# Storing each batch pair's intermediate result with one 128-row transfer instead of two 64-row transfers

**Trace summary.** The page is one execution under the profiler, slowest core; times in us unless marked ns, Lnnn a source line. Parts: engine busy times, 40 slices in busy tenths (PEclk is TensorE's granted clock), DMA queues, the critical chain, the costliest instruction groups (busy, mean ns, idle before and its releaser), DMA issues.

```text
span 697.2 us, 13027 instructions
## 1 busy us (share of the span) xinstructions
PE 621.3 (89%) x4614; PEld 379.4 (54%) x4615; DVE 458.9 (66%) x620; ACT 375.0 (54%) x513; POOL 103.9 (15%) x103
## 2 busy tenths in 40 slices
PE   0789776978988999299999999999999999999996
PEld 0223222324322232167777777777777777777774
DVE  3587749784777886146666666666666666666664
ACT  2589976967767786034444444444444444444442
POOL 2990099960200000000000000000000000000000
PEclk9999979999999999779999999999999999999998
DMA  5598958886899997848999999999999999999982
GB/s 132 189 266 274 313 161 232 255 261 198 232 308 312 308 324 256 313 166 273 298 293 311 301 298 293 308 303 299 300 295 307 300 300 310 297 302 293 311 213 121
DMA packets 64879, 188.73 MB, mean 271 GB/s; under 512 B 10377, under 2 KB 15441, under 8 KB 64849
## 3 DMA queue, kind: packets, MB, share of 16 engines
q1 hardware_dynamic: 64448, 188.25, 85.1%
q10 hardware_dynamic: 400, 0.10, 0.1%
HBM read 118.43 MB, written 67.80 MB: 267 GB/s over the span
## 4 chain that ended last, share of the span: by engine, by line
PE 71%; DMA 10%; DVE 8%; SPq 6%; issue 2%; ACT 2%; DVEq 0%; ACTq 0%
PE psum L983 48%; PE psum L965 8%; PE psum L918 8%; DMA x_scratch<-xt 6%; PE psum L906 6%; DVE xs L764 4%; DVE xt L772 2%; SPq L293 2%; SPq L308 2%; SPq L288 1%; DMA len_i<-in_itok_B_dram 1%; DMA k_bounce<-k_raw 1%; PE psum L928 1%; DMA xt<-in_x_dram 1%; SPq L300 1%
## 5 line engine op out<-in xcount | busy, mean ns | idle before, releaser
L983 PE MATMUL psum<-toep,xs 128*128 128x256 f16 (+3 forms) x2688 | 346.6, 289 | 0.0
L983 PEld LDWEIGHTS psum<-toep,xs 128*128 128x128 f16 x2688 | 247.5, 98 | 88.2 <-issue 2.0
L648 ACT ACTIVATE xs<-psum 128x512 f16<-128x512 f32 x128 | 76.9, 601 | 194.8 <-PE psum L965 194.8
L604 ACT ACTIVATE hid<-psum,bias_all 128x1024 f32<-128x1024 f32 x128 | 135.6, 1109 | 55.6 <-PE psum L908 54.9
L832 DVE SCALAR_TENSOR_TENSOR xs<-psum,xs 128x512 f16<-128x512 f32 x128 | 87.8, 686 | 102.7 <-ACT hid L652 102.7
L918 PE MATMUL psum<-hid,w_sb 128*64 128x512 f32 x512 | 126.4, 612 | 9.3 <-DVE xt L772 4.1
L906 PE MATMUL psum<-xs,w_tab 64*128 64x512 f16 x384 | 98.6, 393 | 34.4 <-DVE xs L764 17.6
L772 DVE SCALAR_TENSOR_TENSOR xt<-psum,b_col,xt 128x1024 f32<-128x1024 f32 x64 | 82.0, 1281 | 69.9 <-PE psum L918 69.9
L764 DVE SCALAR_TENSOR_TENSOR xs<-xt,channel_scale,xs 128x1024 f16<-128x1024 f32 x64 | 107.6, 1683 | 2.0 <-ACT xs L588 2.0
L908 PE MATMUL psum<-xs,w_second 64*128 64x512 f16 x384 | 98.7, 393 | 0.0
L906 PEld LDWEIGHTS psum<-xs,w_tab 64*128 x384 | 32.0, 96 | 119.1 <-issue 90.9
(11 more groups left out here) (109 smaller groups left out, 199.5 us busy)
## 6 DMA issues: line engine op xcount, KB each, us to landing
toep<-k_halves SPq DMA_DIRECT2D x64, 768.0 KB, 7.3
xt<-in_x_dram SPq DMA_DIRECT2D x64, 512.0 KB, 5.2
x_scratch<-xt SPq DMA_DIRECT2D x128, 256.0 KB, 4.0
xt<-x_scratch SPq DMA_DIRECT2D x64, 512.0 KB, 5.7
out_dram<-xt SPq DMA_DIRECT2D x64, 512.0 KB, 3.8
w_second<-w_tab SPq DMA_DIRECT2D x64, 32.0 KB, 4.6
ws_raw<-in_L_cond_W_sess_dram SPq DMA_DIRECT2D x1, 256.0 KB, 8.0
k_bounce<-k_raw SPq DMA_DIRECT2D x1, 256.0 KB, 5.3
```

The source lines that it names most:

```text
L604: nc.scalar.activation(hid[:, s % 2, j, :], flat(hid_banks(s, j)), ACT.Gelu, bias=bias_all[:, bass.ds(2 * p + j, 1)], scale=UNSCALE).then_ ...
L648: nc.scalar.activation(u_hi[:, s % 2, q * (NB // 2):(q + 1) * (NB // 2), :].rearrange("p k b -> p (k b)"), turn_bank(q), ACT.Copy, scale=S ...
L983: ins = M(out_cols, stationary[u], table(half, begin, begin + width), start=start and n == 0, stop=stop and n == 2)
```

**Timings so far.**

| | us |
|---|---|
| median of 3 runs | 694.65 (694.43 to 696.57) |
| the profiled execution | 699.32 |
| its span | 697.2 |
| TensorE matmul busy | 621.3 (89%) |
| VectorE busy | 458.9 (66%) |
| ScalarE busy | 375.0 (54%) |
| DMA queue of SyncE | 85.1% of 16 engines |

**Computes.**

```python
# per batch b, channels c, times t; W, b_ picked by session id
xm  = x * (c < channel_count[b])
h   = gelu(einsum('bct,bch->bht', xm, W_sess[sid]) + b_sess[sid])    # 128 hidden
out = (einsum('bht,hs->bst', h, W2) + b2) * (t < seq_len[b])
x   = x + out
# K: 64 filters of 1,024 taps, from log_dt, C, A
y   = irfft(rfft(x, 2048) * rfft(K, 2048))[..., :1024] + x * D
x   = x + y * (t < conv_len[b])
```

**Modification.** The two stores of a pair (channels of one batch each, 64 rows of 4 KB) become one transfer. Its DRAM side is written as batch of the pair (2), channel (64), time (1,024), its on-chip side as 128 partitions by 1,024. Both move the same bytes to the same addresses. One increment of 16 takes the place of two on the slot's semaphore, and the waits on it count by 16.

```diff
             def store_x1(p, slot):
 
-                for j in range(2):
-                    sp.dma_start(x1_dram[:, bass.ds(2 * p + j, 1), :].rearrange("c b t -> (c b) t"),
-                                 xt[j * H:(j + 1) * H, slot, :]).then_inc(x1_stored[slot], 16)
+                sp.dma_start(x1_dram[:, bass.ds(2 * p, 2), :].rearrange("c j t -> j c t"),
+                             xt[:, slot, :]).then_inc(x1_stored[slot], 16)
...
-                            sp.wait_ge(x1_stored[nxt], 32 * (i + (1 if s > 0 else 0)))
+                            sp.wait_ge(x1_stored[nxt], 16 * (i + (1 if s > 0 else 0)))
...
-                sp.wait_ge(x1_stored[s], 32 * STEPS)
+                sp.wait_ge(x1_stored[s], 16 * STEPS)
```

**After the run.** The edit cost 68.2% of the run time.

The changed kernel takes 1,169.2 us (median of 4 runs, 1,168.9 to 1,169.8) against 694.8 us: 1.682 times as long, 95% interval 1.678 to 1.685. That is 474 us more.

The account below looks back on a forecast made before the run. Two DMA engines carrying each store were taken to bound stage 1: 29 + 751 + 8 = 788 us, 497 us later than before. About 15 us more for handoffs gave 1,207 us in total, range 1,150 to 1,360.

Parts of the forecast that it names:

- two of the sixteen DMA engines carry each store: Stage 1's stores: the destination leads with size 2, so 2 of 16 engines were assumed to carry each store.
- what one of the two engines moves, 290 KB: Stage 1, per pair: 256 KB of store, 32 KB of load and 2 KB of second-half weights, 297,000 bytes.
- The rate of one engine: Stage 1: 405 GB/s over 16 engines, 25.3 each, so a pair takes 11.7 us and 64 pairs 751 us.
- The slow end of the range: Stage 1 at 20.7 GB/s an engine, as in the mixed stretch: 14.3 us a pair, total about 1,360 us.
- the 15 us added for handoffs: Around the convolution kernel's bounce: about 15 us more for handoffs, giving 1,207 us.
- stage 2 begin near 788 us: End of stage 1: 29 + 751 + 8 = 788 us in place of 291, 497 us later.
- Compute hides behind the stores: Stage 1: compute and issue hide behind the two engines' transfers; no time was added for them.
- The other side: Stage 1: rows spread over all 16 engines and the saved issue shortens SyncE's chain, about 691 us; chance of faster 0.06.

**Why the prediction was right.**

1. **Main cause: two of the sixteen DMA engines carry each store.** The forecast assumed it from the destination's pattern, which leads with the batch of the pair, size 2, ahead of the 64 channels. That held, and it cost 474 us. While the changed kernel only stores, the busy share of the 16 engines is 0.13, or 2/16, at 53 GB/s. With a single transfer to the same 128 rows, but the channel leading (and so the rows of a pair at each other's places), the kernel took 689.5 us in place of 1,169.2. With single transfers led by 4, 8 and 16 batches, rows again at other places, it took 869.4, 764.0 and 697.3 us, and the queue's packets grew by 64 for each engine more: 62,528 for 2, then 62,656, 62,912 and 63,424. The Trainium skill, DMA: Bandwidth & Descriptors, section "Why a DMA increments its semaphore by 16 and not by 1", states that the engine count is the largest up to 16 that divides the slowest dimension of both sides; the shares agree, 0.13 for a leading size of 2 and 0.27 for 4.

2. **Bytes, not rows or transfers.** The forecast priced a pair by what one of the two engines moves, 290 KB. With only half of each pair's bytes in the batch-led form, its row count unchanged and the other half in two transfers of 64 rows, each of the two engines moves 178 KB for a pair. The kernel took 903.7 us, and its batch-led stores were 7.2 us apart, against 11.3 us in the steady part of the changed kernel.

3. **The rate of one engine was set a little low.** The forecast took 25.3 GB/s from a short stretch of the kernel before that ran at 405 GB/s, and hence 11.7 us for a pair and 751 us for 64. One engine moved 26.5 GB/s, so a pair takes 297,000 / 26,500 = 11.2 us; the timeline shows 11.3. Over 64 pairs the term was too large by some 30 us, the larger part of the 38 us by which 1,207 lies above 1,169. The slow end of the range took 20.7 GB/s for an engine, from a stretch of the kernel before in which loads and stores overlap. It did not apply with two engines on a store; with eight engines, at 20.1 GB/s for a busy one, it would have.

4. **Of the 15 us added for handoffs about 8 were there, and an overcount of 10 us hid them.** In the changed kernel one pair took 15.9 us from load to load around the bounce of the convolution kernel and one 14.9 us around the storing of its halves, against 11.3 for a steady pair: about 8 us together. On the other hand, the forecast charged all 64 pairs with a load, but eight loads and their weights are issued before the first store. Their share of one engine, 8 x 34 KB, is about 10 us at 26.5 GB/s. Before the 15 us were added, the forecast had stage 2 begin near 788 us, where 763.0 was measured: there the 8 us left out and the 10 us too many nearly cancel, which is luck, and the rate of point 3 is what remains. The 15 us on top make up the rest of the 38. (The slow end of the range, 1,360 us, was added up without them.)

5. **Compute hides behind the stores, as forecast.** TensorE's granted clock was 0.68 to 0.76 in the 70 to 100 us windows of the changed stage 1, between its levels of 1.2 and 2.4 GHz, after gaps in its work, and the mean hidden-layer matmul took 544 ns in place of 393. Hardly any of it is on the chain that ended last, where two groups of stage 1's matmuls have 1% each: SyncE waited for VectorE's result for 16 us in all, and for stores 498 us before its loads. Stage 2 is the same length within 1 us.

6. **The other side.** The forecast gave 691 us if all engines shared the rows, as the saved issue would shorten SyncE's chain. The channel-led transfer took 689.5 us, with stage 2's first load at 280.8 us in place of 291.4. But the transfer led by 16 batches, which all engines carry and which saves the same issue, took 697.3 us against 695.4 for the kernel before, with that load at 291.7 us. So the 1% is shown for one of the two forms, and that it comes from the saved issue is not shown.

**What to carry to other kernels.**

Before you merge transfers, read both access patterns from the left: with 2, 4 or 8 in the outermost dimension of the destination, the transfer ran on that many engines here. Put a multiple of 16 first (16 and 64 used all of them here), and if the layout forbids it, keep the separate transfers: one more issue of 0.6 us is cheap beside a store of 512 KB at 53 GB/s. In a profile, a DMA share that stands still at a small multiple of 1/16 while something waits for a transfer is the sign of it; the mean bandwidth alone reads like spare capacity.

**What was not expected.**

- Eight engines did not give eight times the rate of one on a store alone. With the store led by 8 batches a pair took 5.06 us, where 98 KB at 26 GB/s need 3.9, and letting SyncE run one pair further ahead left the kernel at 771 us and the DMA engines at 212 GB/s. The share of 0.66 fits eight full engines at 20.1 GB/s each; with 2 and 4 engines on a store alone it was 26.5 and 26.8. Why the rate falls is open.
- Two single transfers of 128 rows that both use all engines differ: 689.5 us with 64 channels leading and 697.3 us with 16 batches leading, the latter equal to the kernel before. The rows of DRAM that a store touches differ between them, and so do the chips the two ran on; neither was tested by itself. Against the kernel before, run beside each, the ratios are 0.990 and 1.002.
- One slow pair of engines delays others' data as well. In the changed kernel a load, though spread over all 16, lands 12.4 us after its issue (5.2 before), about one period, which fits its last rows standing behind a store on the two busy engines. ScalarE waited for loads 390 us between 100 and 750 us.
